# Graph attention on one core: turned edges in two PSUM banks, one-hots turned for two groups at once, window ends turned by DMAs through DRAM, and gathers that wait once for two groups

## The diff under test

`ps_edgeT` gets two banks and `ps_turned` is one bank. At each even group TensorE turns the one-hots of two groups into that bank, ScalarE copies them at once, and `onehotT` has two buffers of two groups each. The first and last values of each partition (`far_ends`, and `row_max` copied to `ends_val`) are no longer turned by TensorE and copied by ScalarE, except for the last window: SyncE stores them to DRAM in transposed order, 8 bytes a packet, and loads them as rows. GpSimd waits for products at even groups only, for those that the odd group behind needs. Sums of groups 0 and 1 of a window both come at group 5 of the next one. Left out below: new semaphores, names of banks in the start of the kernel and in a path for unsorted edges.

```diff
@@ -51,7 +51,7 @@
 
 MSG_NEXT = {4: [0, 1], 5: [2], 6: [3], 7: [4]}
 MSG_LAST = {0: [5], 1: [6], 2: [7]}
-SUM_NEXT = {5: [0], 6: [1], 7: [2, 3]}
+SUM_NEXT = {5: [0, 1], 7: [2, 3]}
 SUM_LAST = {0: [4], 1: [5], 2: [6], 3: [7]}
 SUM_END = {0: [4], 1: [5], 3: [6, 7]}
 WARM = {2: 6, 3: 10}
@@ -97,6 +97,8 @@
         max_dram = nc.dram_tensor("max_table", [N + GN, H], F32).ap()
         acc_dram = nc.dram_tensor("acc_table", [N + GN, ZC], F32).ap()
         z_dram = nc.dram_tensor("z_rows", [E, D], F32).ap()
+        far_dram = nc.dram_tensor("far_rows", [H, P, 2], F32).ap()
+        val_dram = nc.dram_tensor("val_rows", [H, P, 2], F32).ap()
         logit_dram = nc.dram_tensor("logit_rows", [E, H], F32).ap()
 
 
@@ -112,14 +114,15 @@
         xr_in = sb("xr_in", [P, 2, D])
         tbuf = sb("tbuf", [P, NT, GT * D])
         edgeT = sb("edgeT", [P, 2, GT, P])
-        onehotT = sb("onehotT", [P, 2, GT, P])
+        onehotT = sb("onehotT", [P, 2, 2 * GT, P])
         src_i = sb("src_i", [P, 2, T], I32)
         dst_i = sb("dst_i", [P, 2, T], I32)
         far = sb("far", [P, 2, T])
         pen = sb("pen", [P, 2, H * T + 1])
         pen_head = sb("pen_head", [P, 2, T])
         pen_tail = sb("pen_tail", [P, 2, T])
-        far_ends = sb("far_ends", [P, 2, 2, H])
+        far_ends = sb("far_ends", [P, 2, H, 2])
+        ends_val = sb("ends_val", [P, H, 2])
         logit = sb("logit", [P, 2, H, T])
         row_max = sb("row_max", [P, H, T])
         seg_max = sb("seg_max", [P, H, T])
@@ -194,8 +197,8 @@
         def ps(name, shape):
             return ctx.enter_context(nc.psum_tensor(name, shape, F32))
 
-        ps_edgeT = ps("ps_edgeT", [P, GT, P])
-        ps_turned = [ps(f"ps_turned{i}", [P, 512]) for i in range(2)]
+        ps_edgeT = [ps(f"ps_edgeT{i}", [P, GT, P]) for i in range(2)]
+        ps_turned = ps("ps_turned", [P, 512])
         ps_z = [ps(f"ps_z{i}", [P, GT, D]) for i in range(2)]
         ps_sum = ps("ps_sum", [P, 512])
         ps_dve = ps("ps_dve", [P, 512])
@@ -210,12 +213,8 @@
         ps_ratio = ps("ps_ratio", [P, GT, D])
 
 
-        def turned(q):
-
-            return ps_turned[q][:, 0:2 * P].bitcast(BF16).rearrange("p (t n) -> p t n", n=P)
-
-        def turned_ends(q):
-            return ps_turned[q][0:H, 2 * P:4 * P]
+        turned = ps_turned[:, :].bitcast(BF16).rearrange("p (t n) -> p t n", n=P)
+        turned_ends = ps_turned[0:H, 0:2 * P]
 
         def halves(ap):
             return ap.bitcast(BF16)[:, 1::2]
...
@@ -302,6 +306,10 @@
         def at(w, g):
 
             return w * NG + g + 1
+
+        def pair_at(w, g):
+
+            return w * (NG // 2) + g // 2 + 1
 
         def wait(eng, s, value):
 
...
@@ -661,6 +669,25 @@
 
                 wait_apart(sp, prep, (w - 1) * PREP, past_sp)
                 load_receiver_indices(b, start)
+
+            def turn_far(w, b):
+
+                wait_apart(sp, prep, w * PREP + PREP, past_sp)
+                sp.dma_start(far_dram.rearrange("h p k -> p h k"), far_ends[:, b, :, :]).then_inc(far_stored, 16)
+
+            def items(w, b):
+
+                wait_apart(sp, far_stored, w * 16 + 16, past_sp)
+                if not isinstance(w, int) or w > 0:
+                    wait_apart(sp, seg, w * SEG, past_sp)
+                sp.dma_start(item_far[:, :, :], far_dram).then_inc(far_landed, 16)
+                wait_apart(sp, ends_ready, w + 1, past_sp)
+                sp.dma_start(val_dram.rearrange("h p k -> p h k"), ends_val[:, :, :]).then_inc(val_stored, 16)
+                wait_apart(sp, val_stored, w * 16 + 16, past_sp)
+                sp.dma_start(item_val[:, :, :], val_dram).then_inc(val_landed, 16)
+                if there(w + 2):
+                    wait_apart(sp, far_landed, w * 16 + 16, past_sp)
+                    turn_far(w + 1, 1 - b)
 
             def finish(w, b):
 
@@ -709,25 +736,34 @@
             load_own(1, first_row(1))
             next_senders(0, 1, 2 * S - M)
             load(2, 0, 2 * S - M)
+            turn_far(0, 0)
+            items(0, 0)
             next_senders(1, 1, 3 * S - M)
             load(3, 1, 3 * S - M)
+            items(1, 1)
             next_senders(0, 2, 4 * S - M)
             finish(0, 0)
             with sp.Fori(2, W // 2 - 1) as i:
                 load(i * 2, 0, i * (2 * S) - M)
+                items(i * 2 - 2, 0)
                 next_senders(1, i, i * (2 * S) + (S - M))
                 finish(i * 2 - 3, 1)
                 load(i * 2 + 1, 1, i * (2 * S) + (S - M))
+                items(i * 2 - 1, 1)
                 next_senders(0, i + 1, i * (2 * S) + (2 * S - M))
                 finish(i * 2 - 2, 0)
             load(W - 3, 0, (W - 3) * S - M)
+            items(W - 5, 0)
             next_senders(1, W // 2 - 1, (W - 2) * S - M)
             finish(W - 6, 1)
             load(W - 2, 1, (W - 2) * S - M)
+            items(W - 4, 1)
             next_senders(0, W // 2, E - CAP)
             finish(W - 5, 0)
             load(W - 1, 0, E - CAP)
+            items(W - 3, 0)
             finish(W - 4, 1)
+            items(W - 2, 1)
             finish(W - 3, 0)
             store(W - 2, 1, first_row(W - 2))
             store(W - 1, 0, N - P)
@@ -748,8 +784,8 @@
             def gathers(w, b, lead, table):
 
                 for g, (a, n) in enumerate(GROUPS):
-                    if not isinstance(w, int) or at(w, g) > lead:
-                        wait_apart(pool, z_ps, at(w, g) - lead, past_pool)
+                    if g % 2 == 0 and (not isinstance(w, int) or at(w, g + 1) > lead):
+                        wait_apart(pool, z_ps, at(w, g + 1) - lead, past_pool)
                     for t in range(a, a + n):
                         nc.gpsimd.indirect_dma_start(
                             gath[b][:, t, :], None, table,
...
@@ -833,33 +869,32 @@
                 nc.tensor.matmul(ps_sum[0:1, 2 * P:2 * P + 2], ones[0:GN, 0:1], counts[:, :], start=True, stop=True)\
                     .then_inc(s_count, 1)
 
-            def turn(w, b, k, g, ends=None):
+            def turn(w, b, k, g):
 
                 a, n = GROUPS[g]
                 q = g % 2
                 if g == 0:
                     pe.wait_ge(edge_landed[b], k * 16 + 16)
-                wait(pe, edgeT_ready, at(w, g) - 1)
+                wait(pe, edgeT_ready, at(w, g) - 2)
                 if first(w) and g or second(w) and g == 0:
                     pe.wait_ge(senders_ready, at(w, g) - 1)
                 for j in range(n):
-                    tr = nc.tensor.transpose(ps_edgeT[:, j, :], edge_buf[:, b, a + j, :], ident[:, :])
+                    tr = nc.tensor.transpose(ps_edgeT[q][:, j, :], edge_buf[:, b, a + j, :], ident[:, :])
                 tr.then_inc(edgeT_ps, 1)
-                pe.wait_ge(onehot_ready, at(w, g))
-                wait(pe, onehotT_ready, at(w, g) - 2)
-                if ends:
-                    ends(q)
-                for j in range(n):
-                    tr = nc.tensor.transpose(turned(q)[:, j, :], halves(OHv[:, b, a + j, :]), ident_half[:, :])
-                tr.then_inc(onehotT_ps, 1)
+                if g % 2 == 0:
+                    pe.wait_ge(onehot_ready, at(w, g + 1))
+                    wait(pe, onehotT_ready, pair_at(w, g) - 1)
+                    for j in range(2 * n):
+                        tr = nc.tensor.transpose(turned[:, j, :], halves(OHv[:, b, a + j, :]), ident_half[:, :])
+                    tr.then_inc(onehotT_ps, 1)
 
             def turn_senders(g):
 
                 a, n = GROUPS[g]
                 pe.wait_ge(gath_landed[0][g], 16 * n)
-                pe.wait_ge(edgeT_ready, at(0, g))
+                wait(pe, edgeT_ready, at(0, g) - 1)
                 for j in range(n):
-                    tr = nc.tensor.transpose(ps_edgeT[:, j, :], gath[0][:, a + j, :], ident[:, :])
+                    tr = nc.tensor.transpose(ps_edgeT[(g + 1) % 2][:, j, :], gath[0][:, a + j, :], ident[:, :])
                 tr.then_inc(senders_ps, 1)
 
             def products(w, b, k, g):
@@ -869,7 +904,7 @@
                 if first(w):
                     pe.wait_ge(senders_ready, at(w, g))
                 pe.wait_ge(edgeT_ready, at(w, g))
-                pe.wait_ge(onehotT_ready, at(w, g))
+                pe.wait_ge(onehotT_ready, pair_at(w, g))
                 wait(pe, z_ready, at(w, g) - 2)
                 if g == 0:
                     if not there(w - 1):
@@ -880,7 +915,7 @@
                     nc.tensor.matmul(ps_z[q][:, j, :], edgeT[:, q, j, :], we_sb[:, :], start=True, stop=False)
                     if first(w):
                         nc.tensor.matmul(ps_z[q][:, j, :], sendersT[:, q, j, :], ws_sb[:, :], start=False, stop=False)
-                    mm = nc.tensor.matmul(ps_z[q][:, j, :], onehotT[:, q, j, :], xr_buf[:, b, :],
+                    mm = nc.tensor.matmul(ps_z[q][:, j, :], onehotT[:, g // 2 % 2, q * GT + j, :], xr_buf[:, b, :],
                                           start=False, stop=True)
                 mm.then_inc(z_ps, 1)
 
```

(117 more changed lines are left out.)

## The computation

```python
sent = jnp.einsum('ef,fhd->ehd', nodes[senders], Ws_k) + Ws_b
e_att = sent + jnp.einsum('ef,fhd->ehd', edges, We_k) + We_b
recv = jnp.einsum('ef,fhd->ehd', nodes[receivers], Wr_k) + Wr_b
logits = jnp.einsum('ehd,do->eho', mish(e_att + recv), attn_w) + attn_b
seg_max = jax.ops.segment_max(logits, receivers, num_segments=n)
w = jnp.exp(logits - seg_max[receivers])
w = w / jax.ops.segment_sum(w, receivers, num_segments=n)[receivers]
out_nodes = jax.ops.segment_sum((w * e_att).reshape(e, 128), receivers, num_segments=n)
x = layernorm(x + out_nodes)
```

## The kernel as it stood

| | |
|---|---|
| time, median of 3 (lowest to highest) | 2105.02 us (2103.58 to 2105.51) |
| profiled execution: its time, its span | 2104.57 us, 2102.7 us |
| mean granted clock of TensorE, share of full speed | 0.904 |
| busy PE, PEld (weight load) | 1703.3 us (81%), 1606.1 us (76%) |
| busy DVE (VectorE) | 1870.6 us (89%) |
| busy ACT (ScalarE) | 1743.0 us (83%) |
| busy POOL (GpSimd) | 1547.1 us (74%) |
| DMA packets, of them under 512 B | 106898, 45851 |
| DMA data | 240.21 MB, 114 GB/s over the span |

### Profiler output for the unedited kernel

One profiled execution on the slowest core, in us unless ns is written; L12 is line 12 of the kernel. 1 busy time (PEld: TensorE's weight loads), 2 busy tenths in 40 slices (PEclk: granted clock), 3 DMA queues, 4 the chain that ended last, 5 costly groups with the idle time before them and its releaser, 6 DMA issues.

```text
span 2102.7 us, 46263 instructions
## 1 busy us (share of the span) xinstructions
PE 1703.3 (81%) x13749; PEld 1606.1 (76%) x13749; DVE 1870.6 (89%) x3941; ACT 1743.0 (83%) x3134; POOL 1547.1 (74%) x1640
## 2 busy tenths in 40 slices
PE   5978888888788788788788888878878878878886
PEld 5868878788777777777777778778768868768776
DVE  3789999999999899899899899899989989989987
ACT  2879989988888888888888888888888888888884
POOL 5677777777777777777777777777777777777772
PEclk9989999999899899889889989989988998998987
DMA  8533433434334333433433433433433333343331
GB/s 234 169 108 99 140 101 105 136 98 138 103 98 131 110 98 109 133 98 103 139 98 98 143 98 98 142 99 98 134 107 98 112 129 98 102 139 98 99 101 27
DMA packets 106898, 240.21 MB, mean 114 GB/s; under 512 B 45851, under 2 KB 72603, under 8 KB 99840
## 3 DMA queue, kind: packets, MB, share of 16 engines
q0 software_dynamic: 52224, 107.06, 18.8%
q1 hardware_dynamic: 53516, 132.54, 18.3%
q10 hardware_dynamic: 1128, 0.25, 0.1%
HBM read 229.98 MB, written 9.74 MB: 114 GB/s over the span
## 4 chain that ended last, share of the span: by engine, by line
DVE 30%; POOL 26%; issue 17%; PE 13%; DMA 11%; DVEq 1%; SPq 0%; POOLq 0%; ACT 0%
POOL landing L754 26%; DMA landing<-xs_table,src_i 10%; DVE tbuf L1278 5%; DVE tbuf L1269 5%; DVE Z L1262 4%; DVE Z L1346 4%; DVE onehot L1250 4%; PE ps_sum L897 3%; PE ps_z L880 3%; PE ps_z L883 3%; DVE ps_dve L1309 1%; DVE logit L1284 1%; DMA x_in<-in_x_dram 1%; DVE item_pen L1305 1%; DVE ends_max L1320 1%
## 5 line engine op out<-in xcount | busy, mean ns | idle before, releaser
L754 POOL DMA_INDIRECT landing<-xs_table,src_i x1600 | 1515.7, 947 | 498.3 <-issue 458.7
L880 PE MATMUL ps_z<-we_sb,edgeT 128*128 128x128 f32 x3264 | 697.2, 298 | 8.9 <-DVE bad L1208 5.2
L883 PE MATMUL ps_z<-xr_buf,onehotT 128*128 128x128 f32 x3264 | 682.3, 294 | 0.0
L897 PE MATMUL ps_sum<-Z,onehot 128*128 128x132 f32 x3200 | 463.1, 293 | 169.6 <-DVE Z L1346 120.0
L880 PEld LDWEIGHTS ps_z<-we_sb,edgeT 128*128 128x128 f32 x3264 | 548.5, 211 | 10.1 <-DVE bad L1208 5.3
L897 PEld LDWEIGHTS ps_sum<-Z,onehot 128*128 128x128 f32 x3200 | 403.7, 198 | 193.5 <-DVE Z L1346 136.2
L883 PEld LDWEIGHTS ps_z<-xr_buf,onehotT 128*128 128x128 f32 x3264 | 547.0, 210 | 0.0
L1051 ACT ACTIVATE tbuf<-Z 128x512 f32<-128x512 f32 x408 | 259.2, 635 | 220.2 <-DVE Z L1262 220.0
L1262 DVE TENSOR_TENSOR Z<-ps_z,landing 128x512 f32<-128x512 f32 x400 | 272.5, 681 | 110.3 <-DMA landing<-xs_table,src_i 106.6
L846 PE MATMUL ps_edgeT<-ident,landing 128*128 128x128 f32 x1632 | 274.0, 293 | 71.4 <-ACT edgeT L1021 65.8
L1250 DVE TENSOR_TENSOR onehot<-iota_f,ps_dve 128x512 f32<-128x512 f32 x408 | 273.2, 670 | 38.6 <-PE ps_sum L897 38.6
(11 more groups left out here) (131 smaller groups left out, 1111.3 us busy)
## 6 DMA issues: line engine op xcount, KB each, us to landing
landing<-in_edge_attr_dram SPq DMA_DIRECT2D x51, 2048.0 KB
landing<-xs_table,src_i POOLq DMA_INDIRECT x1600
x_in<-in_x_dram SPq DMA_DIRECT2D x51, 64.0 KB
xr_in<-xr_table SPq DMA_DIRECT2D x51, 64.0 KB
out_dram<-y_out SPq DMA_DIRECT2D x51, 64.0 KB
xr_buf<-xr_table SPq DMA_DIRECT2D x50, 64.0 KB
xs_table<-landing SPq DMA_DIRECT2D x2, 896.0 KB
Z<-in_x_dram SPq DMA_DIRECT2D x2, 672.0 KB
```

The source lines that it names most:

```text
L754: nc.gpsimd.indirect_dma_start(gath[b][:, t, :], None, table, bass.IndirectOffsetOnAxis(ap=src_i[:, b, t:t + 1], axis=0))\
L880: nc.tensor.matmul(ps_z[q][:, j, :], edgeT[:, q, j, :], we_sb[:, :], start=True, stop=False)
L883: mm = nc.tensor.matmul(ps_z[q][:, j, :], onehotT[:, q, j, :], xr_buf[:, b, :], start=False, stop=True)
L897: mm = nc.tensor.matmul(sums_of(w)[:, 0:ZC], OHv[:, b, t, :], Zv[:, b, t, :], start=(t == 0), stop=(t == T - 1))
```

## On the chip

The edit cost 4.7% of the run time.

| | before | after |
|---|---|---|
| time, median (lowest to highest, 8 runs each) | 2105.75 us (2103.58 to 2107.47) | 2205.6 us (2197.86 to 2213.27) |
| ratio, 95% interval | | 1.0474 (1.045 to 1.0497) |
| profiled execution's span | 2102.7 us | 2208.1 us |
| mean granted clock of TensorE | 0.904 | 0.938 |

Slower by 100 us, far outside the range of 2102 to 2128 us.

The account below looks back on a forecast made before the run. The prediction took GpSimd's gathers, 40.0 us a window, to bound the kernel in the steady stretch. Its terms summed as 2105.0 - 2 + 3.7 + 1.5 = 2108.2 us, predicted as 2108 us, range 2102 to 2128.

Parts of the forecast that it names:

- The bad case: On VectorE, pairs and DRAM trips together take more than its slack, 0.5 us a window, giving 2130 us.
- The trips have two VectorE steps, near 10 us, and should fit.: The ends' trips through DRAM have two VectorE steps, near 10 us, to complete in, and should fit.
- VectorE has about 2 us a window free.: VectorE waits 106.6 us in total for landings, so about 2 us a window are free there.
- The sums come later, by 0.5 us: TensorE's even turns wait for a later one-hot; sums behind them may come 0.5 us later, inside VectorE's slack.
- +3.7 us at the start: At GpSimd's throttled start, waiting for one group of products more costs 3.7 us in all, reaching the end.
- 2 us off for the waits dropped: GpSimd loses half of its waits: about 0.01 us for each of 200 dropped, 2 us off.
- Small packets delay landings, +1.5 us once.: The DRAM trips' 1024 small packets a window delay landings, perhaps +1.5 us once.

## Afterwards

### Why the prediction was wrong

The prediction was 2108 us (2102 to 2128); the kernel took 2205.6 us, 4.7% more than before. The bad case that the prediction named, 2130 us, lay outside its own range.

**The main cause** is VectorE's wait for the window ends' rows, which come back from DRAM later than it reaches them: 143.1 us for the values and 21.9 us for the segment keys, 3.3 us a window. With all DMAs kept but this wait moved three groups later, and the scans that need the rows reading zeros, the kernel took 2117.4 us. The round trip alone, put into the kernel before, lifts VectorE's window from 37.2 us, below the 40.0 us that GpSimd's gathers need, to 40.5 us, above it; with the rest of the change it is 41.7 us.

**"The trips have two VectorE steps, near 10 us, and should fit."** This is the step that failed. The time there was about 8.9 us, from 1448.6 to 1457.5 us of the run in the window looked at, and 0.7 us of it were already a wait for the segment keys. The trip took 11.1 us: 0.9 us until SyncE issued the store, 8.0 us until it had landed, 2.2 us until VectorE had the rows. I put no term for the store against the two steps. Two things made it long. SyncE had issued 2 MB of edges 3.0 us ahead of it in the same queue: with the trip issued first the same store took 4.5 us instead of 8.6 (medians), and the kernel 2120.7 us. And it is 512 packets of 8 bytes: as 128 packets of 32 bytes behind the same edges, which leaves the rows in another order, it took 6.6 us, and the kernel 2126.9 us. In three windows with no edge load just ahead the two forms took 4.5 to 5.0 and 1.5 to 2.0 us. By the Trainium skill, "DMA: Bandwidth & Descriptors", section "Two DMAs through the same engine are not ordered", descriptors of one queue of a DMA engine start in order; the fall from 8.6 to 4.5 us agrees with that, though it would also come from engines shared with the edge load. By the same page of the Trainium skill, section "Why small descriptors are slow (HBM only)", each packet and each descriptor has a fixed cost; the fall from 8.6 to 6.6 us with a quarter of the packets agrees in direction.

**VectorE has about 2 us a window free.** Right in kind, and low: it had 40.0 - 37.2 = 2.8 us, as the first windows of the kernel before show. I had spread VectorE's 106.6 us of waiting for landings over all 51 windows; 105.0 of them lie in the 39 windows from 9 to 48, 2.7 us in each. The bad case that I named, 0.5 us a window beyond the slack, was too small: it was 1.7 us in the 42 later windows and 4.5 us in the first seven, where GpSimd's lead would have let VectorE run at 37.2. These give 1.7 x 42 + 4.5 x 7 = 103 us.

**The sums come later, by 0.5 us, "inside its slack".** The size was about right (69.3 us of waiting for sums in all, against 38.6: 0.6 us a window), and this is inside the slack only where the slack is still there. Without the round trip (the scans over the partitions reading rows of zeros), with the paired one-hots and GpSimd's paired wait kept, the kernel took 2110.6 us, 7.4 more than before. The round trip alone cost 46.6 us. Both together cost 100: the trip had used up the slack, and behind that what the rest of the change added to VectorE's window, 1.2 us from 40.5 to 41.7, counted in full. I priced each term against the same slack.

**GpSimd's paired wait: +3.7 us at the start, 2 us off for the waits dropped.** The sign and the start's size hold: alone it made the kernel slower by 0.25% (0.15 to 0.35%), 3.2 to 7.4 us, which has room for 3.7 and none for 3.7 - 2, and GpSimd's second long wait at the start ended 4.4 us later, counted from the first scan over the partitions. Nothing of the 2 us was seen: GpSimd's pace deep in the run was 40.1 us with the waits halved and 40.0 with all of them.

**Small packets delay landings, +1.5 us once.** No row stood behind this size, and it is not what they did in the changed kernel: there VectorE's add no longer waited for landings at all, because VectorE itself was late. What the round trip's DMAs cost with nobody waiting for them, 2117.4 us with them against 2110.6 us without, is somewhere from nothing to 9 us, not resolved.

### What to carry to other kernels

Read the slack of the engine that runs second from a stretch where the first one doesn't hold it back, add up everything that a change puts into its window, and only then compare with the pace of the first: two changes that cost 46.6 and 7.4 us one by one cost 100 together here. A round trip through DRAM is priced from its issue, by what stands ahead of it in its queue at that moment and by its number of packets, not by its bytes: 4 KB issued 3 us behind a 2 MB load took 8.6 us here, and 4.5 us without that load ahead. If a small DMA lies on a path that something waits for, issue it ahead of the bulk load that has a window to spare, and store in few packets.

### What the runs showed of the hardware

- The gathers' queue (52224 packets, 107.06 MB in every run) had packets in work for 18.8% of the 16 engines' span before and for 26.2% beside the stores of 8-byte packets, also 26.6% in the kernel with the round trip alone; with the stores as 32-byte packets it was 18.3%. So beside the 8-byte packets of one queue those of another took up 1.4 times the share of the span. It depends on where they stand too: with the same 8-byte stores issued ahead of the edge load the share was 23.1%. What this cost in time is not resolved (nothing to 9 us).
- A store of 4 KB from SBUF to DRAM took, from its issue until the load that waited for it was issued, 8.6 us as 512 packets of 8 bytes and 6.6 us as 128 packets of 32 bytes (medians) with a load of 2 MB issued 3 us ahead of it in the same queue, and 4.5 to 5.0 and 1.5 to 2.0 us in the three windows with no such load in the 12 us before it.
- TensorE's mean granted clock was 0.904 before and 0.938 after, with the engine busy for 1703.3 and 1619.6 us. It was granted more and waited more: the engine's clock was no measure of the kernel's speed.
